# Feeding a graph layer's node projections: x in three parts, transposes among the projection rows

## What was changed

x arrives in three parts of 3, 4 and 4 tiles, the third behind the projection weights in the queue, and the first two parts are measured and normalized one by one. Three tiles are transposed, then the row loop starts; each row n is followed by the transposition of tile n + 3. The weights' low part comes ahead of all xnTl. The third part's moments stand behind row 1's copies on VectorE, its normalization behind row 2's. The transposes use banks 1, 2 and 7, and the product w_columns uses bank 0. The weights have a semaphore of their own, and gate_w is waited for with the late loads.

```diff
-        X_PARTS = [(0, NT // 2), (NT // 2, NT)]
+        X_PARTS = [(0, 3), (3, 7), (7, NT)]
+        AHEAD = 3
+        XN_BANK = [(1, 2, 7)[n % 3] if n < NT - 2 else (2, 7)[n - (NT - 2)] for n in range(NT)]
...
+            load_x(0)
+            load_x(1)
+            sp.dma_start(cw[:, :, 0:D], w_sa...).then_inc(cw_in, 16)
+            sp.dma_start(cw[:, :, D:2 * D], w_gcn...).then_inc(cw_in, 16)
             (wsT, ac, cv)
+            load_x(2)
+            (gatew, then adj_sb)
...
 # ScalarE
+            root_first(0)
+            act.wait_ge(cw_in, 32)
+            act.activation(cwh[:, :, :], cw[:, :, :], ACT.Copy).then_inc(cwh_ready, 1)
+            high_xn(0)
+            high_xn(1)
+            root_first(1)
+            high_xn(2)
             for n in range(NT):
+                if n == 2:
+                    root_first(2)
+                if n + AHEAD < NT:
+                    high_xn(n + AHEAD)
                 act.wait_ge(node_psum, n + 1)
                 (copies of row n)
...
 # VectorE
+            moments(0)
+            norm_first(0)
+            dve.wait_ge(cwh_ready, 1)
+            dve.tensor_tensor(cwl[:, :, :], cw[:, :, :], cwh[:, :, :].bitcast(F32), ALU.subtract).then_inc(cw_ready, 1)
+            low_xn(0)
+            dve.wait_ge(u_psum, 1)
+            dve.tensor_copy(cv[:, :, 4:6], ...).then_inc(u_ready, 1)
+            moments(1)
+            low_xn(1)
+            norm_first(1)
+            low_xn(2)
+            dve.memset(node[:, :, D:D + 1], 1.0)
+            for n in range(NT):
+                if n + AHEAD < NT:
+                    low_xn(n + AHEAD)
+                take_node(n)
+                if n == 1:
+                    moments(2)
+                if n == 2:
+                    norm_first(2)
...
 # TensorE
             def node_row(n):
-                pe.wait_ge(xnT_ready, max(n + 1, (NT - 1 - 3) // 4 * 4 + 3 + 1))
+                pe.wait_ge(xnT_ready, n + 1)
...
-            for n in range(NT):
+            for n in range(AHEAD):
                 transpose_xn(n)
-                if n == 3:
-                    w_columns()
+            w_columns()
             pe.wait_ge(cw_ready, 1)
             for n in range(NT):
                 node_row(n)
+                if n + AHEAD < NT:
+                    transpose_xn(n + AHEAD)
                 if n:
                     left_row(n - 1)
             left_row(NT - 1)
```

More of the change, by code:

```diff
@@ L207, in graph_attention_and_routed_experts @@
         A_BANK, B_BANK, Y_BANK, X_BANK = (0, 2), (1, 3), (4, 5, 6), 7
-        x_in = [sem(f"x_in{i}") for i in range(2)]
-        par_in, adj_in, late_in = sem("par_in"), sem("adj_in"), sem("late_in")
+        x_in = [sem(f"x_in{i}") for i in range(3)]
+        cw_in, par_in, adj_in, late_in = sem("cw_in"), sem("par_in"), sem("adj_in"), sem("late_in")
         const_set, masks, numbers = sem("const_set"), sem("masks"), sem("numbers")
@@ L313, in graph_attention_and_routed_experts @@
         TAKE_META = 7
-        X_PARTS = [(0, NT // 2), (NT // 2, NT)]
+        X_PARTS = [(0, 3), (3, 7), (7, NT)]
+        NXP = len(X_PARTS)
         TAKE_X_FIRST = (7, 9)
@@ L351, in _, with load_x @@
         def _(sp):
-            for i, (a, b) in enumerate(X_PARTS):
+            def load_x(i):
+                a, b = X_PARTS[i]
                 sp.dma_start(xres[:, a:b, :], x[a * P:b * P, :].rearrange("(n p) d -> p n d", p=P)).then_inc(x_in[i], 16)
-            sp.dma_start(cw[:, :, 0:D], w_sa.rearrange("(k p) n -> p k n", p=P)).then_inc(par_in, 16)
-            sp.dma_start(cw[:, :, D:2 * D], w_gcn.rearrange("(k p) n -> p k n", p=P)).then_inc(par_in, 16)
+            load_x(0)
+            load_x(1)
+            sp.dma_start(cw[:, :, 0:D], w_sa.rearrange("(k p) n -> p k n", p=P)).then_inc(cw_in, 16)
+            sp.dma_start(cw[:, :, D:2 * D], w_gcn.rearrange("(k p) n -> p k n", p=P)).then_inc(cw_in, 16)
             sp.dma_start(wsT[:, :, :], w_saT.rearrange("(k p) n -> p k n", p=P)).then_inc(par_in, 16)
@@ L359, in _ @@
             sp.dma_start(cv[:, :, 0:4], attn_cols.rearrange("(k p) n -> p k n", p=P)).then_inc(par_in, 16)
-            sp.dma_start(gatew[:, :, :], gate_w.rearrange("(k p) n -> p k n", p=P)).then_inc(par_in, 16)
+            load_x(2)
+            sp.dma_start(gatew[:, :, :], gate_w.rearrange("(k p) n -> p k n", p=P)).then_inc(late_in, 16)
             sp.dma_start(adj_sb[:, :, :], adjT.rearrange("(n p) i -> p n i", p=P)).then_inc(adj_in, 16)
@@ L544, in _, with root_first, high_xn @@
         def _(act):
[L546 to L550, removed]
-            for n in range(NT):
+            def root_first(i):
+                a, b = X_PARTS[i]
+                act.wait_ge(var_ready, i + 1)
+                act.activation(rstd[:, a:b], rstd[:, a:b], ACT.Sqrt).then_inc(std_ready, 1)
+            def high_xn(n):
                 act.wait_ge(xnT_psum, n + 1)
                 act.activation(xnTh[:, :, n * P:(n + 1) * P],
-                               ps[n % 4][:, 0:KD * P].rearrange("p (k t) -> p k t", k=KD),
+                               ps[XN_BANK[n]][:, 0:KD * P].rearrange("p (k t) -> p k t", k=KD),
                                ACT.Copy).then_inc(xnTh_ready, 1)
+            root_first(0)
[5 more added lines that the diff above has]
+            high_xn(2)
             def take_srow(b):
@@ L621, in _ @@
                     part = slice(*GROUPS[q])
-                    act.wait_ge(var_ready, 2 + q)
+                    act.wait_ge(var_ready, NXP + 1 + q)
                     act.activation(rstd[:, part], rstd[:, part], ACT.Sqrt).then_inc(std_ready, 1)
@@ L743, in link, with moments @@
                 dve.wait_ge(dve_step, steps[0])
-            for i, (a, b) in enumerate(X_PARTS):
+            def moments(i):
+                a, b = X_PARTS[i]
                 dve.wait_ge(x_in[i], 16)
@@ L749, in _, with norm_first, low_xn, take_node @@
                     last = dve.bn_stats(stats[:, n, :], xres[:, n, :])
[L750 to L762, removed]
+                link(last)
+                for n in range(a, b):
+                    last = dve.bn_aggr(mv[:, n, :], stats[:, n, :])
+                link(last)
+                dve.tensor_scalar(rstd[:, a:b], mv[:, a:b, 1], EPS, None, ALU.add).then_inc(var_ready, 1)
+            def norm_first(i):
+                a, b = X_PARTS[i]
+                dve.wait_ge(std_ready, i + 1)
+                link(dve.reciprocal(rstd[:, a:b], rstd[:, a:b]))
+                for n in range(a, b):
+                    dve.tensor_scalar(xn[:, n, 0:D], xres[:, n, :], mv[:, n, 0:1], rstd[:, n:n + 1],
+                                      ALU.subtract, ALU.mult).then_inc(xn1_ready, 1)
+            def low_xn(n):
                 dve.wait_ge(xnTh_ready, n + 1)
                 cols = slice(n * P, (n + 1) * P)
-                dve.tensor_tensor(xnTl[:, :, cols], ps[n % 4][:, 0:KD * P].rearrange("p (k t) -> p k t", k=KD),
+                dve.tensor_tensor(xnTl[:, :, cols], ps[XN_BANK[n]][:, 0:KD * P].rearrange("p (k t) -> p k t", k=KD),
                                   xnTh[:, :, cols].bitcast(F32), ALU.subtract).then_inc(xnT_ready, 1)
-                if n == 3:
[L769 to L775, removed]
+            def take_node(n):
                 dve.wait_ge(node_psum, n + 1)
@@ L782, in _ @@
                 dve.tensor_copy(srep[:, n % 2, :], scol[:, n, 2:3].to_broadcast([P, P])).then_inc(srep_ready, 1)
+            moments(0)
[4 more added lines that the diff above has]
+            dve.wait_ge(u_psum, 1)
+            dve.tensor_copy(cv[:, :, 4:6], ps[0][:, 0:2 * KD].rearrange("p (k c) -> p k c", k=KD)).then_inc(u_ready, 1)
+            moments(1)
[11 more added lines that the diff above has]
+                    norm_first(2)
             dve.wait_ge(adj_in, 16)
@@ L800, in _ @@
             dve.sem_inc(adj_free, 1)
-            dve.wait_ge(late_in, 48)
+            dve.wait_ge(late_in, 64)
             link(dve.tensor_tensor(att[:, :, :], xb[:, :, D:D + 2], scol[:, :, 0:2], ALU.add))
@@ L834, in norm @@
                     q = firsts.index(n)
-                    dve.wait_ge(std_ready, 2 + q)
+                    dve.wait_ge(std_ready, NXP + 1 + q)
                     part = slice(*GROUPS[q])
@@ L1099, in w_columns @@
             def w_columns():
-                pe.wait_ge(par_in, 16 * 6)
+                pe.wait_ge(par_in, 16 * 3)
                 for c in range(KD):
                     for k in range(KD):
-                        last = pe.matmul(ps[7][:, 2 * c:2 * c + 2], wsT[:, k, c * P:(c + 1) * P], ac[:, k, :],
+                        last = pe.matmul(ps[0][:, 2 * c:2 * c + 2], wsT[:, k, c * P:(c + 1) * P], ac[:, k, :],
                                          start=(k == 0), stop=(k == KD - 1))
@@ L1108, in transpose_xn @@
                 pe.wait_ge(xn1_ready, n + 1)
-                if n >= 4:
-                    pe.wait_ge(xnT_ready, n - 3)
+                earlier = [q for q in range(n) if XN_BANK[q] == XN_BANK[n]]
+                if earlier:
```

(3 more changed lines are left out.)

## What the kernel has to compute

```python
h_in = layernorm(x)
h = h_in @ W_sa                       # projection 1
s_left = h @ a_sa[0, :256]
s_right = h @ a_sa[0, 256:]
e = where(adj != 0, exp(-leaky_relu(s_left[:, None] + s_right[None, :], 0.01)), 0)
x_a = (e / (sum(e, axis=1) + 1e-5)) @ h
x_b = adj @ (h_in @ W_gcn) + b_gcn    # projection 2
# gates attn_a, attn_b from h_in and adj @ h_in
x = x + sigmoid(attn_a * x_a + attn_b * x_b)
# then: x = x + experts(layernorm(x)), a shared expert and 4 of 16 routed ones
```

## Baseline

| what | value |
|---|---|
| median of 3 runs | 976.61 us |
| the profiled execution's own time | 975.16 us |
| its span | 973.1 us |
| mean granted clock of TensorE | 0.976 |
| busy over the span: PE, DVE, ACT, POOL | 92%, 60%, 48%, 31% |
| PE busy from 0 to 10, 10 to 15 and 15 to 20 us | 0.00, 3.03, 3.89 us |
| PE busy from 20 to 100 us | 79.74 us |
| share of the DMA engines from 0 to 10 us | 0.84 |

### Its profile

The page is one execution under the profiler, slowest core; times in us unless marked ns, Lnnn a source line. Parts: engine busy times, 40 slices in busy tenths (PEclk is TensorE's granted clock), DMA queues, the critical chain, the costliest instruction groups (busy, mean ns, idle before and its releaser), DMA issues. The chain is left out here.

```text
span 973.1 us, 19558 instructions
## 1 busy us (share of the span) xinstructions
PE 894.3 (92%) x6356; PEld 866.3 (89%) x6356; DVE 583.3 (60%) x1197; ACT 464.4 (48%) x927; POOL 300.9 (31%) x238
## 2 busy tenths in 40 slices
PE   4999998999998989999799989999989998999993
PEld 4888887999998989999799989999989998989983
DVE  6276779854355554457545666474657776756561
ACT  3465234333354444456445555454645555645541
POOL 4000121077303122115420654132055523442351
PEclk9999999999999999999999999999998999999997
DMA  9990224033135152134623567262464656654222
GB/s 343 296 235 1 98 78 142 34 109 114 56 84 156 33 145 61 28 90 127 188 55 88 150 164 201 42 170 56 113 164 125 202 147 169 188 138 130 62 35 68
DMA packets 62901, 118.91 MB, mean 122 GB/s; under 512 B 7072, under 2 KB 36136, under 8 KB 62832
## 3 DMA queue, kind: packets, MB, share of 16 engines
q1 hardware_dynamic: 42224, 94.75, 33.0%
q0 software_dynamic: 9968, 12.61, 7.5%
q10 hardware_dynamic: 10672, 11.09, 3.7%
HBM read 93.49 MB, written 26.32 MB: 123 GB/s over the span
## 5 line engine op out<-in xcount | busy, mean ns | idle before, releaser
L1232 PE MATMUL bank<-xTh,w_high 128*128 128x256 f32 (+4 forms) x1144 | 260.0, 309 | 31.6 <-issue 29.1
L1017 DVE TENSOR_TENSOR hl<-hid,hh 128x256 fp32r<-128x256 f32 (+3 forms) x286 | 173.2, 606 | 159.6 <-ACT hh L649 159.5
L452 POOL TENSOR_TENSOR w_low<-stage,w_high 128x768 fp32r<-128x768 f32 x72 | 128.9, 1799 | 439.6 <-DVE xTl L859 314.1
L1232 PE MATMUL bank<-xTh,w_low 128*128 128x256 f32 (+4 forms) x1144 | 252.8, 303 | 0.0
L1232 PE MATMUL bank<-xTl,w_high 128*128 128x256 f32 (+4 forms) x1144 | 251.3, 301 | 0.5 <-DVE xTl L859 0.5
L649 ACT ACTIVATE hh<-hid 128x256 fp32r<-128x256 f32 (+3 forms) x286 | 130.8, 457 | 228.3 <-DVE hid L1027 121.9
L1232 PEld LDWEIGHTS bank<-xTh,w_high 128*128 128x128 f32 (+1 forms) x1144 | 182.5, 189 | 37.1 <-issue 33.7
L1027 DVE TENSOR_TENSOR hid<-hid,bank 128x256 f32<-128x256 f32 (+3 forms) x286 | 134.2, 469 | 126.2 <-PE bank L1232 123.3
L1232 PEld LDWEIGHTS bank<-xTh,w_low 128*128 128x128 f32 (+1 forms) x1144 | 187.5, 189 | 0.5
L1232 PEld LDWEIGHTS bank<-xTl,w_high 128*128 128x128 f32 (+1 forms) x1144 | 186.5, 189 | 1.3 <-DVE xTl L859 0.9
L1243 PE MATMUL bank<-w_low,hh 128*128 128x256 f32 (+1 forms) x682 | 177.2, 285 | 0.0
(11 more groups left out here) (160 smaller groups left out, 655.1 us busy)
## 6 DMA issues: line engine op xcount, KB each, us to landing
stage<-in_w_ffn SPq DMA_DIRECT2D x170, 384.0 KB, 3.3
expert_inputs<-fill SPq DMA_DIRECT2D x19, 546.0 KB, 13.5
xg<-expert_inputs ACTq DMA_DIRECT2D x23, 409.5 KB, 4.9
adj_sb<-in_adjT SPq DMA_DIRECT2D x1, 7744.0 KB, 24.0
stage<-in_w_ffn SPq DMA_DIRECT2D x17, 304.0 KB, 2.9
out<-token_sums SPq DMA_DIRECT2D x1, 1354.0 KB, 5.8
token_sums<-ysb ACTq DMA_DIRECT2D x3, 384.0 KB, 3.0
token_sums<-ysb,dest POOLq DMA_INDIRECT x51
```

Source lines behind the costliest of these rows:

```text
L452: pool.tensor_tensor(piece(WL, j), raw(e, j), piece(WH, j).bitcast(F32), ALU.subtract).then_inc(low_pool, 1)
L1017: dve.tensor_tensor(hl[0:r, c % 2, 0:n], hid[0:r, c % 2, 0:n], hh[0:r, c % 2, 0:n].bitcast(F32), ALU.subtract).then_inc(hl_ready, 1)
L1232: last = pe.matmul(ps[bank[c % 2]][0:r, 0:n], w[:, o:o + r], x[:, k, 0:n], start=(s == 0), stop=(s == len(terms) - 1))
```

## Forecast, written ahead of the run

TensorE's late start was taken as the bound, with TensorE full afterwards. An 8.1 us earlier start, less 3 us for transposes and 1.5 us for waits and slow pace, gave 3.6 us: 973.0 us, range 970.5 to 976.8 us.

## Timing with the edit

The edit hardly moved the run time (-0.43%).

The changed kernel takes 972.1 us against 976.56 us before (medians of 22 runs each): a ratio of 0.9957, with a 95% interval of 0.9943 to 0.997. It is faster by 4.5 us (0.46% by the medians, 0.43% by the ratio), inside the range of 970.5 to 976.8 us and 0.9 us from the 973.0 us that were predicted. The profiled executions differ by more, 968.49 against 975.16 us. Their start times explain 4.86 us of it; the stretch from the first expert product on took 816.8 us against 818.5 us, and the mean granted clock of the two executions was 0.981 and 0.976.

What follows compares the result with a forecast made beforehand.

Steps and rivals of the forecast that it cites:

- The start of the rows: Ahead of the projection rows: the first row starts at about 11.5 us, 8.1 us earlier than before.
- The first part of x: Load ahead of the rows: the first three tiles of x land near 4.8 us.
- The transposes among the rows: In the row loop: eight tiles now transposed there, 0.49 us a tile in the slow case, give back about 3 us.
- Waits and slow pace: In the early rows: VectorE's later moments and norms ahead of copies, plus slower matmuls, give back about 1.5 us.
- early rows at the slower pace for longer: In the first projection rows: matmuls may stay at the slower pace longer; part of the 1.5 us given back.
- The way to the other side: First six rows: VectorE becomes the chain, 7 us of new waits, kernel about 979 us; no chance of its own given.

## Afterwards

### Why the prediction was right

**Main cause.** TensorE was the engine that held up the rest from its first projection on, and it started late. The change lets the first projection row start at 11.07 us instead of 19.63 us, 8.56 us earlier; 3.70 us are given back among the rows, and the remaining 4.86 us pass on unshortened, since TensorE has hardly a gap until the experts: the adjacency products start at 39.44 us instead of 44.30 us, the first expert product at 149.72 us instead of 154.58 us. The median fell by 4.5 us, from 976.56 to 972.1 us, and the interval of the ratio (0.9943 to 0.9970) stands for 2.9 to 5.6 us.

**It takes both halves.** With the three parts and the early weights but all transposes ahead of the rows, the first row started at 22.88 us, the adjacency products at 46.70 us, and the kernel took 977.45 us against 975.77 us before. With the transposes among the rows but x in two parts, all of it normalized ahead of the weights' split, the first row started at 16.61 us, the adjacency products at 42.65 us, and the kernel took 974.78 us. The changed kernel took 970.04 us beside them. Here the early data helped only where TensorE could use it at once, and the interleaving alone brought 1.65 of the 4.86 us, with the first tiles held behind the norms of the last.

**The start of the rows** was predicted at 11.5 us and came at 11.07 us. The first part of x landed at 4.00 us where 4.8 us had been estimated. The prediction named w_columns, the small product ahead of the rows, as the last thing in front of them, and it was: it waited for its own load until 9.35 us. Before the change TensorE had not only transposed ahead of 19.63 us, as the prediction has it; w_columns ran there too, for 1.71 us from 13.70 us on.

**The transposes among the rows** were the term sized worst: 3 us, from 0.49 us a tile ahead of the rows, taken as the slow case. In the row loop a tile adds 0.18 us to its row, 1.4 us for eight. The 0.49 us hold no wait; they are the price at TensorE's slow pace. The changed kernel needs 1.51 us for its first three tiles, and with TensorE kept busy ahead of them the same three took 0.82 us, 0.27 us a tile. All eight tiles among the rows come after TensorE's pace has risen.

**Waits and slow pace** were put at 1.5 us and were 2.2 us. The third part's moments on VectorE hold ScalarE's root, a tile's high part and row 2's copies, and TensorE stands for 1.15 us behind the fourth row and 0.25 us behind the fifth. With these moments left out (tiles 7 to 10 normalized with those of tiles 3 to 6) both waits were gone and the stretch from the first row to the adjacency products was 1.73 us shorter. Most of the rest is the first row, 0.31 us, and 0.19 us of that is TensorE's wait for VectorE's norm of the fourth tile. The named cause "early rows at the slower pace for longer" did not add anything in the profiled execution: the pace rose at the end of the first row, as before the change. The two mis-sized terms have opposite signs, and with the 0.5 us at the start they leave the sum 1.3 us low (3.6 against 4.86 us). The mechanism was right; that the forecast of 973.0 us came within 0.9 us of the median is in part luck: 1.6 us too much for the transposes stand against 0.7 us too little for the waits, and the median fell by a little less than the start times did.

**The way to the other side**, VectorE as the chain of the first six rows with up to 7 us of waits, was real as a mechanism and a third as large: the second part's moments and norms run beside the slow first row and hold its end by 0.19 us, and the third part's moments take 1.7 us.

**What was not settled.** The instant at which TensorE's matmuls come closer differs between executions. One kernel (the one without the third part's moments) run twice had it once before its second row (14.96 us) and once in its third (20.65 us). The adjacency products began at 37.80 and at 40.70 us; 0.38 us of the 2.90 us are a later first row, the other 2.52 us lie between it and the adjacency products. Of the seven profiled executions without extra work on TensorE, this one alone rose later than in its first row. It may be a part of the spread of the runs (968.49 to 975.88 us for the changed kernel); that was not shown, and what decides the instant is open.

### What to carry to other kernels

Where the bounding engine starts late, count what its first product needs and put only that in front: the first part of the data and the operands that must be split. Put the rest between its own products, with the other engines' work for later parts placed where they idle. Price work that moves into the bounding engine's stream by how far it pushes the next product there (0.18 us here), not by its duration in the stretch that it comes from (0.49 us, at half the pace). Before a start is moved, check that the engine has no gap between it and the end: here 110.28 us passed from the adjacency products to the first expert product in every version, so the profile settled in tenths of a microsecond what the whole times, with their spread of some microseconds, could not.

### What the runs showed of the hardware

In the first rows 512-column matmuls start 0.43 us apart, later 0.23 us apart. 512 columns in 0.43 us are 1.2 a nanosecond, and in 0.23 us they are 2.2, near TensorE's two levels of 1.2 and 2.4 GHz. Yet the view of windows gives a granted clock of 1.00 for both. This is the window of 16 to 18 us in the execution with the late rise, TensorE alone (stretch, its length, busy, clock, DMA share, GB/s):

```profile
16.00:18.00 2.00, 2.00 (x6) 1.00 0.99 408
```

Only six matmuls touch these 2 us, with 1.00 beside them. This 1.00 is not a grant. The clock records in that trace begin at 20.74 us, with the rise to the full clock, and the view counts time without a record as full clock. The first record of every trace here stands where the matmuls come closer: at 22.83 us in the kernel before, at 14.19 and 14.60 us in the two executions of the changed kernel, at 14.46 us in the second one without the third part's moments. Behind the first record the view can be trusted, as in the kernel with TensorE busy ahead, where the records begin at 7.24 us:

```profile
10.00:12.00 2.00, 2.00 (x13) 1.00 1.02 420
12.00:14.00 2.00, 0.37 (x4) 1.00 1.00 408
14.00:16.00 2.00, 2.00 (x7) 0.52 1.00 411
16.00:18.00 2.00, 2.00 (x12) 0.63 1.05 428
18.00:20.00 2.00, 2.00 (x14) 1.00 1.02 417
```

The 1.00 of the first line stands beside matmuls 0.23 us apart, the 0.52 and 0.63 beside the slow second row. So ahead of the first record the clock has to be read from the distance of the starts. The Trainium skill, "TensorE: Matmul & The Clock Gate", section "Seeing it yourself", warns that the recorded clock events have been seen to be unreliable on this chip. The traces here do not bear that out, with a record at 20.74 us beside matmuls that come closer at 20.65 us. The Trainium skill says on the same page, under "What's actually happening", that the number of slow matmuls at the start differs between runs of the same kernel. The executions here agree, with the rise before 14.96 us in one run and at 20.65 us in another.

Work ahead of time brought the rise forward but did not hold it. With 14 and 4 extra products from 2.44 us on, the first row ran 0.23 us apart from 10.62 us. TensorE then waited 1.63 us; the clock fell at 14.07 us, just behind the wait, and the next row ran 0.43 us apart. A wait of 1.16 us in the fourth row of the same execution was followed by no fall. A first row that runs fast into a wait won nothing here: the adjacency products started at 40.25 us, against 39.44 and 39.80 us without the extra products.
